# Second projection written out in five phases, and a token's two experts found by two maxima

**Trace summary.** How to read it: one execution, slowest core, us unless ns; L and a number is a source line. 1 busy time by engine, 2 the same in 40 slices (tenths; PEclk the granted TensorE clock), 3 DMA queues, 4 the chain that set the end, 5 groups by cost and what they waited for, 6 DMA issues and landing times. The chain is left out here.

```text
span 14064.8 us, 260336 instructions
## 1 busy us (share of the span) xinstructions
PE 12984.7 (92%) x97380; PEld 11619.0 (83%) x97380; DVE 11863.3 (84%) x14148; ACT 11309.3 (80%) x13047; POOL 8423.1 (60%) x5584
## 2 busy tenths in 40 slices
PE   8999759999999999999999999999999887889975
PEld 6878439999999999999999999999978666778853
DVE  3444559999999999999999999999878888978852
ACT  3323339999999999999999999999967777879931
POOL 0000249999999999999999999999800000000056
PEclk9999879999999999999999999999999999999977
DMA  3000351331331332332232223223200004510065
GB/s 103 17 33 16 101 154 33 103 106 34 107 102 36 108 99 60 90 96 86 68 90 90 69 85 94 81 69 99 63 28 26 28 27 166 210 49 26 6 204 179
DMA packets 1126611, 1138.75 MB, mean 81 GB/s; under 512 B 121537, under 2 KB 994689, under 8 KB 1117793
## 3 DMA queue, kind: packets, MB, share of 16 engines
q1 hardware_dynamic: 1055248, 901.72, 20.8%
q0 software_dynamic: 70992, 233.28, 5.5%
HBM read 726.23 MB, written 408.62 MB: 81 GB/s over the span
## 5 line engine op out<-in xcount | busy, mean ns | idle before, releaser
L1844 ACT ACTIVATE distances_diff<-distances_aq,distances_aks 128x1024 f32<-128x1024 f32 x7680 | 7998.3, 1141 | 176.3 <-DMA distances_aq<-rows 134.3
L1805 PE MATMUL distances_d_ps<-ident,distances_diff 128*128 128x128 f32 x61440 | 7220.8, 275 | 118.3 <-ACT distances_diff L1844 114.3
L1805 PEld LDWEIGHTS distances_d_ps<-ident,distances_diff 128*128 128x128 f32 x61440 | 6697.7, 141 | 575.1 <-ACT distances_diff L1844 518.0
L1764 POOL TENSOR_TENSOR distances_p_acc<-distances_p_acc,distances_p_max 128x1024 f32<-128x1024 f32 x2048 | 4887.5, 2386 | 74.0 <-POOL distances_p_acc L1764 3.5
L1860 DVE SCALAR_TENSOR_TENSOR distances_m_ps<-distances_bq,distances_dks,distances_m_ps 128x1024 f32<-128x1024 f32 x2560 | 3287.0, 1284 | 31.4 <-DMA distances_bq<-rows 29.1
L1860 DVE SCALAR_TENSOR_TENSOR distances_m_ps<-distances_fq,distances_dks,distances_m_ps 128x1024 f32<-128x1024 f32 x2560 | 3288.9, 1285 | 7.3 <-DMA distances_fq<-rows 3.5
L1759 POOL TENSOR_SCALAR distances_p_max<-distances_pq,distances_pks 128x1024 f32<-128x1024 f32 x2048 | 2280.1, 1119 | 7.4 <-DMA distances_pq<-rows 6.7
L739 POOL DMA_DIRECT2D attended<-l_o x64 | 45.6, 713 | 1552.2 <-DVE l_o L937 1507.0
L419 PE MATMUL attend_o_ps<-attend_v,attend_t 128*128 128x256 f32 x4096 | 957.3, 379 | 0.0
L915 DVE TENSOR_TENSOR l_t<-l_t_ps,l_t 128x512 fp32r<-128x512 f32 x1024 | 691.0, 687 | 202.4 <-ACT l_t L968 194.9
L377 POOL DMA_DIRECT2D t<-attend_o x64 | 34.6, 540 | 1316.0 <-DVE attend_o L503 1316.0
(11 more groups left out here) (263 smaller groups left out, 15915.8 us busy)
## 6 DMA issues: line engine op xcount, KB each, us to landing
dist<-distances_d SPq DMA_DIRECT2D x512, 512.0 KB, 3.6
distances_d<-dist SPq DMA_DIRECT2D x256, 512.0 KB, 5.4
l_s<-dist SPq DMA_DIRECT2D x32, 4096.0 KB, 12.2
distances_aq<-rows SPq DMA_DIRECT2D x80, 1536.0 KB, 16.0
distances_fq<-rows SPq DMA_DIRECT2D x32, 1536.0 KB, 9.1
distances_bq<-rows SPq DMA_DIRECT2D x32, 1536.0 KB, 10.2
parts<-project_sT POOLq DMA_DIRECT2D x64, 576.0 KB, 4.4
distances_pq<-rows POOLq DMA_DIRECT2D x16, 1536.0 KB, 8.2
```

The costliest lines, as they stand in the source:

```text
L1764: pool.tensor_tensor(p_acc[:, u, :], p_acc[:, u, :], p_max[:, n % 3, :], ALU.add).then_inc(sum_done, 1)
L1805: mm = pe.matmul(d_ps[:, par, t * P:(t + 1) * P], src[:, t * P:(t + 1) * P], ident[:, :], is_transpose=True, start=start and t * P % BANK ...
L1844: act.activation(diff[:, (N_SCALAR * g + n) % TURN, :], aq_sb[:, n, :], ACT.Abs, bias=aks_sb[:, half, t, n:n + 1], scale=0.5).then_inc(abs ...
```

**Old kernel.**

| what | value |
|---|---|
| median of 3 runs | 14067.23 us (14064.22 to 14073.0) |
| the profiled execution's own time | 14066.42 us |
| its span in the profile | 14064.8 us |
| first instruction of `project1` / of the distances after it | 1495.87 us / 2030.33 us |
| `project1`, 1600 to 1916 us, L1393 products on TensorE | 151.0 us busy in the row of their group, x316 |
| `project1`, 1600 to 1916 us, L1448 turned parts copied by ScalarE | 44.8 us, x40, 1119 ns each |
| `route`, last logits copied / slots made (L2293) | 13480.77 us / 13513.52 us |

**Computes.**

```python
# x: (2, 64, 64, 256), seen as t: 8192 tokens of 256
t = conv_attention(x)                     # softmax(q k) v over 4096 positions, plus x
n = layernorm(t)
q, k, v = (n @ W + b for W, b in ...)     # 4 heads of 64, for all tokens
outs = [softmax(q k / 8) v,               # head 0
        softmax(q k / (|q| |k|)) v,       # head 1: cosine
        softmax(-sum|q - k|) v,           # head 2: L1 distance
        softmax(-sqrt(sum (q - k)^2)) v]  # head 3: L2 distance
t = t + concatenate(outs)
u = layernorm(t)
probs = softmax(u @ router_w.T)           # 8 experts
rw, re = top_k(probs, 2); rw = rw / max(sum(rw), 1e-12)
t = t + u + sum over the token's two experts of rw * (gelu(u @ w1 + b1) @ w2 + b2)
```

**Modification.** In `project1` the loops are written out, each instruction on VectorE and ScalarE mostly takes both tiles of a pair, and a turn interleaves steps of five different pairs: statistics of pair k+2, normalising and products of k+1, taking the products of k, forms and high parts of k-1, low parts of k-2, and the turning of the parts of k-3. Buffers are widened to two, three or four pairs. Six scalings and copies per tile go from VectorE to ScalarE. GpSimd stores with five transfers for a pair instead of eight, and no longer waits for a pair's stores to end before it issues the next ones; the waits stand at the buffers' next writers. In `route` the two experts come from two maxima: the expert with the largest probability is marked (of equals the first, by a row of numbers 8 to 1), 2 is taken off its probability, and the second is found the same way. The weights are the two maxima over their sum, and pair 0 is now the better expert, where it was the one with the lower slot.

```diff
-        x_sb = a.sb("x", [P, 2, D])
...
+        x_sb = a.sb("x", [P, 4, 2, D])
...
+        split = a.sb("split", [P, 3, 2, 3 * PH, 2, E], F32R)
+        last = a.sb("last", [P, 3, 2, E + 2])
+        junk = a.sb("junk", [P, 4, E])
+        ks_sb = a.sb("ks", [P, 3, 2, KS])
+        v_full = a.sb("v_full", [P, 3, 2 * H, E])
+        v_sb = a.sb("v", [P, 3, 2 * H, 2, E], F32R)
+        sT_sb = a.sb("sT", [P, 2, 3 * PH, 2, P], F32R)
+        lT_sb = a.sb("lT", [E + 2, 2, 2, P])
...
-        def pipelined(eng, early, late):
...
+        def turns(*steps):
+            for k in range(-2, NP + 3):
+                for step, lag in steps:
+                    if 0 <= k - lag < NP:
+                        step(k - lag)
...
-            with sp.Fori(0, PAIRS1) as k:
...
+            for k in range(NP):
+                if k >= 4:
+                    sp.wait_ge(n_ready, k - 3)
+                sp.dma_start(x_sb[:, k % 4, :, :], x_tiles[:, 2 * k:2 * k + 2, :]).then_inc(x_in[k % 4], 16)
...
+            for k in range(NP):
+                s = k % 3
+                pool.wait_ge(split_ready, k + 1)
+                pool.dma_start(ks_tiles[:, 2 * k:2 * k + 2, :], ks_sb[:, s, :, :]).then_inc(kv_out[s], 16)
+                for t in range(2):
+                    pool.dma_start(v_rows[(2 * k + t) * P:(2 * k + t + 1) * P, :, :],
+                                   v_sb.bitcast(F32)[:, s, t * H:(t + 1) * H, :, :]).then_inc(kv_out[s], 16)
+                pool.wait_ge(sT_copied, 2 * k + 2)
+                tokens = slice(2 * k * P, 2 * (k + 1) * P)
+                pool.dma_start(part_blocks[:, :, tokens], sT_sb.bitcast(F32)[:, k % 2, :, :, :]).then_inc(parts_out[k % 2], 16)
+                pool.dma_start(rows2[:, tokens], lT_sb[:, k % 2, :, :]).then_inc(parts_out[k % 2], 16)
+            for s in range(3):
+                pool.wait_ge(kv_out[s], 48 * len(range(s, NP, 3)))
...
+            def turn_split(k, t):
+                pe.wait_ge(split_ready, k + 1)
+                if 2 * k + t:
+                    pe.wait_ge(sT_copied, 2 * k + t)
+                for m in range(3 * PH):
+                    pe.transpose(sT_ps[:, m * P:(m + 1) * P], split.bitcast(F32)[:, k % 3, t, m, :, :], ident[:, :])
+                pe.transpose(sT_ps[0:E + 2, LAST:LAST + P], last[:, k % 3, t, :], ident[:, :]).then_inc(sT_ready, 1)
...
+            turns((turn_first, 3), (turn_normal, -1), (turn_second, 3), (project, -1))
...
+            def root(k):
+                act.wait_ge(var_ready, k + 1)
+                if k >= 2:
+                    act.wait_ge(rstd_ready, k - 1)
+                act.activation(std[:, k % 2, :], mean_var[:, k % 2, :, 1], ACT.Sqrt, bias=eps[:, :]).then_inc(std_ready, 1)
...
+            def scaled(k):
+                s = k % 3
+                q, kk = raw[:, k % 2, Q:4:2, :, :], raw[:, k % 2, K:4:2, :, :]
+                f = forms[:, k % 2, :, :, :, :]
+                act.wait_ge(raw_ready, k + 1)
+                if k >= 2:
+                    act.wait_ge(split_ready, k - 1)
+                act.mul(f[:, :, Q, 0, :], q[:, :, SDP, :], float(E) ** -0.5)
+                act.mul(f[:, :, Q, 2, :], q[:, :, L2, :], -2.0)
+                act.copy(f[:, :, K, 0:PH:2, :], kk[:, :, SDP:L2 + 1:L2 - SDP, :])
+                if k >= 3:
+                    act.wait_ge(sT_ready, 2 * (k - 2))
+                    act.wait_ge(kv_out[s], 48 * (k // 3))
+                act.mul(last[:, s, :, 0:E], q[:, :, L1, :], 2.0)
+                act.mul(ks_sb[:, s, :, 0:E], kk[:, :, L1, :], 2.0)
+                act.mul(ks_sb[:, s, :, E:2 * E], kk[:, :, L1, :], -1.0).then_inc(scaled_ready, 1)
+            def high(k):
+                s = k % 3
+                act.wait_ge(scaled_ready, k + 1)
+                act.wait_ge(forms_ready, k + 1)
+                act.copy(split[:, s, :, 0:PH, 0, :], forms[:, k % 2, :, Q, :, :])
+                act.copy(v_sb[:, s, :, 0, :], v_full[:, s, :, :])
+                for t in range(2):
+                    ins = act.copy(split[:, s, t, PH:2 * PH, :, :],
+                                   forms[:, k % 2, t, K, :, :].unsqueeze(2).broadcast_to([P, PH, 2, E]))
+                ins.then_inc(high_ready, 1)
...
+            turns((take_first, 3), (take_normal, -1), (take_second, 3), (scaled, 1), (norms, 0), (high, 1), (root, -2))
...
+            def invert(k):
+                dve.wait_ge(std_ready, k + 1)
+                dve.reciprocal(rstd[:, k % 2, :], std[:, k % 2, :]).then_inc(rstd_ready, 1)
...
+                dve.tensor_tensor(v_full[:, k % 3, :, :].rearrange("p (t h) e -> p t (h e)", t=2),
+                                  p_ps[:, :, 2 * HE:3 * HE], biased(2 * HE, HE), ALU.add)
...
+                dve.tensor_tensor(raw[:, k % 2, :, :, :].rearrange("p (t q) h e -> p t (q h e)", t=2),
+                                  p_ps[:, :, 0:2 * HE], biased(0, 2 * HE), ALU.add).then_inc(raw_ready, 1)
...
+                dve.tensor_tensor(square[:, k % 2, :, :, :], normed, normed, ALU.mult).then_inc(square_ready, 1)
+                dve.wait_ge(square_ready, k + 1)
...
+                dve.tensor_reduce(norm2[:, k % 2, :, :].rearrange("p t (q h) -> p (t q) h", q=2), square[:, k % 2, :, :, :],
+                                  AX.X, ALU.add).then_inc(norm2_ready, 1)
...
             def make_forms(k):
...
+                s = k % 3
+                squares = norm2[:, k % 2, :, :]
+                dve.wait_ge(norm_ready, k + 1)
+                if k >= 2:
+                    dve.wait_ge(forms_ready, k - 1)
+                dve.reciprocal(rnorm[:, k % 2, :, :], norm[:, k % 2, :, :]).then_inc(rnorm_ready, 1)
+                if k >= 3:
+                    dve.wait_ge(sT_ready, 2 * (k - 2))
+                    dve.wait_ge(kv_out[s], 48 * (k // 3))
+                dve.tensor_copy(last.bitcast(F32R)[:, s, :, E:E + 1], squares[:, :, 3:4]).then_inc(last_high, 1)
+                dve.tensor_copy(ks_sb[:, s, :, NORM_AT:NORM_AT + 1], squares[:, :, 1:2])
+                dve.tensor_scalar(ks_sb[:, s, :, NORM_AT + 1:NORM_AT + 2], squares[:, :, 1:2], -1.0, None, ALU.mult)
+                for t in range(2):
+                    dve.tensor_tensor_reduce(junk[:, 2 * (k % 2) + t, :], raw[:, k % 2, 2 * t + K, L1, :], share_sb[:, :], 1.0, 0.0,
+                                             ALU.mult, ALU.add, ks_sb[:, s, t, 2 * E:2 * E + 1])
+                dve.wait_ge(last_high, k + 1)
+                dve.tensor_tensor(last[:, s, :, E + 1:E + 2], squares[:, :, 3:4], last[:, s, :, E:E + 1], ALU.subtract)
+                dve.wait_ge(rnorm_ready, k + 1)
+                if k >= 2:
+                    dve.wait_ge(split_ready, k - 1)
+                for t in range(2):
+                    for m, at in ((Q, 0), (K, 2)):
+                        ins = dve.tensor_scalar(forms[:, k % 2, t, m, 1, :], raw[:, k % 2, 2 * t + m, COS, :],
+                                                rnorm[:, k % 2, t, at:at + 1], None, ALU.mult)
+                ins.then_inc(forms_ready, 1)
...
+            turns((invert, -1), (normalise, -1), (take_products, 0), (square_sums, 0), (statistics, -2), (make_forms, 1),
+                  (aggregate, -2), (low, 2))
...
-            for j in range(EXPERTS):
-                pj = probs[:, :, j:j + 1]
-                dst = rank if j == 0 else above
-                if j + 1 < EXPERTS:
-                    step(dve.tensor_tensor(dst[:, :, j + 1:], pj.broadcast_to([P, MT, EXPERTS - 1 - j]),
-                                           probs[:, :, j + 1:], ALU.is_ge))
-                step(dve.tensor_tensor(dst[:, :, 0:j + 1], pj.broadcast_to([P, MT, j + 1]),
-                                       probs[:, :, 0:j + 1], ALU.is_gt))
-                if j:
-                    step(dve.tensor_tensor(rank[:, :, :], rank[:, :, :], above[:, :, :], ALU.add))
+            order = marks_sb[:, ORDER_AT:ORDER_AT + EXPERTS].unsqueeze(1).broadcast_to([P, MT, EXPERTS])
+            for c in range(TOP):
+                step(dve.tensor_reduce(best[:, c, :], probs[:, :, :], AX.X, ALU.max))
+                step(dve.tensor_tensor(above[:, :, :], probs[:, :, :],
+                                       best[:, c, :].unsqueeze(2).broadcast_to([P, MT, EXPERTS]), ALU.is_equal))
+                step(dve.tensor_tensor(above[:, :, :], above[:, :, :], order, ALU.mult))
+                step(dve.tensor_reduce(row[:, :], above[:, :, :], AX.X, ALU.max))
+                step(dve.tensor_tensor(chosen[:, c, :, :], above[:, :, :], per_token(row), ALU.is_equal))
+                if c + 1 < TOP:
+                    step(dve.scalar_tensor_tensor(probs[:, :, :], chosen[:, c, :, :], -2.0, probs[:, :, :],
+                                                  ALU.mult, ALU.add))
             dve.wait_ge(preset, PRESETS)
-            step(dve.tensor_scalar(sums[:, 0, SHIFT:, :], rank[:, :, :], float(TOP), None, ALU.is_lt))
-            step(dve.tensor_scalar(rank[:, :, :], rank[:, :, :], float(TOP), None, ALU.is_lt))
```

(223 more changed lines are left out.)

86 lines of the change are left out of this document (13 added, 73 removed).

**Effect.** Faster: a run takes 1.5% less time than it did.

The changed kernel took 13854.72 us (median, 13848.54 to 13856.66) against 14070.11 us for the kernel before, measured with it: a ratio of 0.9846, 95% interval 0.9834 to 0.9859.

The account below looks back on a forecast made before the run. The prediction took a round trip between engines, none full, to bound the second projection. From 14067 us it took 139 for that stage and 8 for the routing, giving 13920 us, 13870 to 13980 in 8 of 10 cases.

Parts of the forecast that it names:

- round trip: Second projection: no engine full, 15.8 us a pair set by waits between VectorE, ScalarE and TensorE, which interleaving five pairs covers.
- TensorE keeps 11.1 us a pair at the present clock: Second projection: TensorE's work per pair stays 11.1 us at granted clock 0.78, of which products are 6.83.
- 11.2 us a pair: Second projection: estimated new period; 32 pairs are 358 us, 395 with start, fill and drain, against 534 before.
- about 9.5 us: Second projection: TensorE's time per pair at full clock, with the products at about 5.3 us.
- about 1 us of waiting: Second projection: TensorE still waits about 1 us for the single turned buffer to be copied out.
- fill and drain: Second projection, around the 32 pairs: 25 us of fill and drain, with 12 us of start besides.
- the chain of 10.4 us: Second projection: made forms over ScalarE's high parts and root back to VectorE's next turn, about 10.4 us.
- VectorE at about 9.2 us a pair: Second projection: VectorE falls from 10.8 us, by six scalings a tile moved to ScalarE and pairs in one instruction.
- ScalarE at about 8: Second projection: ScalarE rises from 5.8 to about 8 us a pair, taking six scalings a tile from VectorE.
- the routing: Routing: comparisons and thresholds of 12.4 and 0.9 us become 8.6; with fewer weight and mask steps, about 8 us less.
- the 2.8 allowed for them: Routing's end: fewer weight and mask steps give about 2 us and the tail at most 2.8.
- a slower outcome: Second projection: new semaphores or 1.4 times denser stores stretch a pair over 16 us; at 17, about 14110 us; chance 0.01.

**Why the prediction was right in direction and wrong in size.**

**The cause.** The forecast was 13920 us, 147 less than before; measured were 13854.72 us, 215 less. The change takes 203 of its 215 us from the second projection, where five pairs of tiles are now interleaved. With every other part of the change kept and only the order of the steps put back, the kernel took 14069.48 us, the time of before (14068.45 beside it), and the stage 546.0 us instead of 331.7. That order gain has two parts. With TensorE's pauses filled by useless transposes, in the old order, the stage took 478.4 us: 67.6 us are TensorE's clock, the other 146.7 us are the round trip VectorE, ScalarE, TensorE, ScalarE, whose waits now have another pair's work in them. But by estimate the order alone would not have done it: at the 10.8 us a pair that VectorE needed before, the stage would have taken some 360 to 390 us at the least (32 turns of 10.0 to 10.8 us, and 44 around them). Of this only the move of the scalings was measured, at 12.7 us of the kernel.

**Right: the stage was bound by a round trip and not by an engine.** The forecast took it so, and that interleaving would cover the waits. In the kernel before, no engine was more than about 70% busy at 15.8 us a pair; now TensorE and VectorE are at 89 and 91%. VectorE's wait for the root of the variance fell from 3.9 to 0.7 us a pair.

**Wrong, and the failed step: "TensorE keeps 11.1 us a pair at the present clock", and from it 11.2 us a pair.** TensorE has 8.0 us, and a turn takes 8.99. The clock was held fixed at the 0.78 of the old trace, though that trace had TensorE pausing 30% of the time and the change was about to fill those pauses. The forecast even stated what full clock would give (about 9.5 us, and about 1 us of waiting) and then chose 11.2, the present clock's number. And the 9.5 was itself too high: it took 1.5 us off for the products, from one pair with 6.83 us, where the mean of 20 pairs was 7.55. At full clock the products take 5.33 us, 2.2 less, and the turn of the normalised tiles 0.60 instead of 1.19; these two make 2.8 of the 3.1 us from 11.1 to 8.0. The error of 2.2 us a turn (11.2 to 8.99) times 32 is 71 us; fill and drain took 44 us, where 37 with the start had been put, which gives 7 us back, and the stage came out at 331.7 us instead of 395. The kernel before, with nothing changed but 21 useless transposes a pair in the pauses, ran at clock 0.98 and took 13999.17 us, 69 less than beside it. This behaviour is also described in the Trainium skill, "TensorE: Matmul & The Clock Gate", section "A second HAM failure mode: psum-queue depth-cycling": frequent short idle times between groups of matmuls let the clock swing between its two levels and cost throughput. The traces here agree: with pauses of at most 2.5 us each the mean granted clock was 0.78, between the levels of 1.2 and 2.4 GHz, and with one of 1.0 us a turn it was 1.00.

**Wrong: the chain of 10.4 us from the made forms over ScalarE's high parts and root back to VectorE.** At full clock it would have been as long as TensorE's 9.5 us and its wait of about 1, and it is not even the limit. The turn is 8.99 us and holds that chain, so the chain is shorter than the turn. VectorE waits 0.7 us in it for the root. An addition of about 0.55 us on VectorE, ahead of the forms, left the time at 13850.34 us (3.1 us more in the stage); the same amount on TensorE made it 13872.85 (13.4 more in the stage). What sets the period is TensorE's own order: 8.0 us of work and 1.0 us in which it waits for ScalarE to empty the one buffer of turned parts. This last wait was forecast at about 1 us, and is 1.02. The forecast named no terms of the chain, so which of them was too long stays open.

**Too high, and without weight: VectorE at about 9.2 us a pair and ScalarE at about 8.** They have 8.2 and 6.5 (181.91 and 143.71 us busy over 22.2 turns in 200 us), and neither sets the turn. The six scalings that left it are worth 12.7 us of the kernel: with them back on VectorE in the interleaved order it took 13867.42 us. In the old order VectorE's saving buys nothing. The larger instructions save a fixed part, as the rows of the squares show, before and after:

```profile
L1502 DVE TENSOR_TENSOR project_square<-project_raw 128x256 f32<-128x256 f32 x40 | 16.4, 410 | 0.0
```

```profile
L1523 DVE TENSOR_TENSOR project_square<-project_raw 128x512 f32<-128x512 f32 x22 | 15.2, 692 | 0.8
```

Two of 0.41 us became one of 0.69. The Trainium skill, "VectorE: DVE Perf Modes", section "The TRN2 errata", tells of a fixed extra latency that an instruction reading from SBUF pays whatever its size; the trace agrees.

**Right: the routing.** Forecast 8 us less, measured 8.8 (90.4 to 81.6 us from the last logits to the list of tokens). The part up to the running sums went from 13.28 to 8.69 us. The four weight steps at the end had kept the list waiting 2.4 us of the 2.8 allowed for them; VectorE now waits 0.37 us there for TensorE's list. The steps before them are serial on VectorE, so each one less is its 0.72 us less.

**Not seen: a slower outcome.** The risk named was the new semaphores or the denser stores stretching a pair to 17 us. DMA's share rose from 0.46 to 0.75 (239 GB/s), and GpSimd waits for ScalarE's copies (94.0 us in 200), while the waits view has no compute engine waiting for a store.

**What to carry to other kernels.**

When a stage waits on a round trip with all engines at 50 to 70%, cheaper instructions alone may move nothing: the order decides, and the test is to put only the order back. Once the order is changed they count, as the fullest engine then sets the period. When a change fills TensorE's pauses, work the forecast out at the full clock as well, and give that case the weight, since the granted clock of the old trace belongs to the old pauses. Take the cost at the old clock from the mean of many turns and not from one. Once engines are near 90%, the sequence of the fullest one with its single-buffered wait is the floor, and some 0.5 us of extra work on each full engine in turn shows which one that is.

**What was not expected of the hardware.**

Useless work made the kernel faster: 21 transposes of 128x128 a pair raised the granted clock from 0.78 to 0.98 and took 68 us out of a stage of 534.5, and 25 did it again from 0.72 to 0.99 with 67.6 us. The products alone went from 7.55 us a pair at 0.78 to 5.43 at 0.98, which is as much as the 2.1 us by which a pair got shorter.
